# A vision tower with a retrieval feed-forward: the two parts put into one program, and the first gates of both halves put ahead of the exponentials

### What does this kernel compute?

```python
h = layernorm-patches(x) @ lin_w + ...                     # tokens, 64 images x 37 rows, 256 wide
h = h + attention(layernorm(h))                             # 16 heads of 16
z = layernorm(h)
sim = einsum('btphn,hkpn->pbthk', (z @ Wq)..., keys)        # 4 heads, 2 x 64 keys
sc, ix = top_k(sim, 8); all = sc[0][..., :, None] + sc[1][..., None, :]
scores, pk = top_k(all, 8)                                  # 8 of 1024 experts for each head
w = silu(z . down_embed[idx]) * softmax(scores)
out = h + silu(z @ Wg + bg) * (z @ Wu + bu) @ Wd + bd + w . up_embed[idx]
```

### What does the change do?

Both parts stand in one block: each engine goes on from A's loop to B's without a barrier. B's buffers are laid over those of A that are no longer in use by then (`room` gives its addresses back). TensorE transposes the second pair (tiles 2 and 3) in A's last body, into the PSUM bank of the similarities and not into that of the expert products. B's tiles 4 and 5 are loaded, and `up` with them, in A's last bodies. On ScalarE the rounding of `wd` moves behind the copy of the first similarities, and the order of B's start is new: tile 0's exponentials come behind the gates and the SiLUs of both halves of the first pair, where before they stood between them and the next `ups`. VectorE chooses tile 0's best pairs ahead of A's last residual. The loops behind that start keep their order.

```diff
         def hfT_bank(p):
-            return ps_e[:, 0, :] if p else ps_m
+            return ps_e[:, 0, :] if p >= 2 else ps_m

         def transpose_pair(pe, p):
...
-            if p:
+            if p == 1:
+                pe.wait_ge(q["sims_ready"], 1)
+            elif p:
                 pe.wait_ge(q["silu_ready"], 2 * p - 1)
...
+        def room(*tensors):
+            with ExitStack() as stack:
+                return [stack.enter_context(nc.sbuf_tensor(name, shape, dt)) for name, shape, dt in tensors]
...
 # SyncE
+                    if has(0) and not has(1):
+                        sp.wait_ge(h1_stored[0], 16 * 4)
+                        sp.wait_ge(h1_stored[1], 16 * 3)
+                        load_h(4)
+                        load_h(5)
+                        sp.wait_ge(wide_lo, 1)
+                        sp.dma_start(up[:, :, :], I["up"]).then_inc(w_b3, 16)
...
 # VectorE, in A's last body, and behind A's loop
+                    if has(-1) and not has(0):
+                        top_keys(dve, 0)
+                        top_pairs(dve, 0)
+                        best_pairs(dve, 0)
+                        relative(dve, 0)
                     if has(-1):
                         residual(*tile_at(j, u, -1))
...
-                    if has(-1) and not has(0):
-                        low_wide(3, wd_lo, wd, wd_hi)
...
-                stats(dve, 4)
-                aggregate_f(dve, 4)
-                mlp(0)
-                split_hid(0)
-                split_hfT(dve, 1)
-                for t in range(-1, NB + 1):
+                for v in (4, 5):
+                    stats(dve, v)
+                    aggregate_f(dve, v)
+                split_hfT(dve, 1)
+                pair_sums(0, 0)
+                low_wide(3, wd_lo, wd, wd_hi)
+                mlp(0)
+                split_hid(0)
+                pair_sums(0, 1)
+                mlp(1)
+                head_sums(0)
+                log_sum_exp(0)
+                split_hid(1)
+                for n in range(PH):
+                    pick(0, n)
+                rest_of(0)
+                for t in range(NB + 1):
...
 # ScalarE, behind A's loop
-                act.preload_act_table_set("silu_and_others")
-                expert_silu(0)
-                norm_f(act, 2)
-                norm_f(act, 3)
-                ups(0)
-                gates(0)
-                ups(1)
-                round_hfT(act, 1)
-                round_hid(0)
-                for t in range(-1, NB - 1):
+                norm_f(act, 2)
+                norm_f(act, 3)
+                round_wide(wd_hi, wd)
+                act.preload_act_table_set("silu_and_others")
+                expert_silu(0)
+                ups(0)
+                round_hfT(act, 1)
+                gates(0)
+                ups(1)
+                round_hid(0)
+                gates(1)
+                expert_silu(1)
+                round_hid(1)
+                act.preload_act_table_set("natural_log_exp_and_others")
+                exp_best(0)
+                norm_f(act, 4)
+                norm_f(act, 5)
+                log_sums(0)
+                shares(0, 0)
+                shares(0, 1)
+                ups(2)
+                shares(0, 2)
+                shares(0, 3)
+                act.preload_act_table_set("silu_and_others")
+                for t in range(NB - 1):
...
 # TensorE
                     pe.wait_ge(wide_lo, 3)
                     ups_product(pe, 0)
+                    transpose_pair(pe, 1)
                     project_o(*last)
                     gates_product(pe, 0)
...
-                    if t % 2 and (t + 3) // 2 < NP:
+                    if t >= 1 and t % 2 and (t + 3) // 2 < NP:
                         transpose_pair(pe, (t + 3) // 2)
```

More of the change, by code:

```diff
@@ new lines, in vit_tower @@
+        xin, xT, xT_hi, xT_lo = room(
+            ("xin", [C, 2, PD], F32), ("xT", [128, 2, KP, C], F32),
+            ("xT_hi", [128, KP, C], F32R), ("xT_lo", [128, KP, C], F32R))
+        gate = sb("gate", [128, HM, PW])
+        upp = sb("upp", [128, HM, PW])
+        epair = sb("epair", [128, 2, XR, NK])
+        spare("room_x", 512)
+        wu, wg = room(("wu", [128, KD, F], F32), ("wg", [128, KD, F], F32))
+        pair = sb("pair", [128, PH, XR, NK])
+        (down,) = room(("down", [128, KD, NE], F32))
@@ new lines, in vit_tower @@
+        coef = sb("coef", [128, 2, 2, NE])
+        hid_hi = sb("hid_hi", [128, 2, KF, PW], F32R)
+        hid_lo = sb("hid_lo", [128, 2, KF, PW], F32R)
+        wT = sb("wT", [128, NE // 128, 128])
+        hr = sb("hr", [128, 2, D])
+        bd = sb("bd", [128, D])
+        erel = sb("erel", [128, PH, T8])
+        zsum = sb("zsum", [128, PH])
+        log_z = sb("log_z", [128, PH])
+        picked = sb("picked", [128, PH])
+        picked_sum = sb("picked_sum", [128, 1])
+        heads_one = sb("heads_one", [128, 1])
@@ new lines, in rows_at @@
+        def rows_at(t):
+            return N - 128 if t == NB - 1 else t * 128
+        x_loaded = [ctx.enter_context(nc.semaphore(f"x_loaded{u}")) for u in (0, 1)]
+        xT_loaded = [ctx.enter_context(nc.semaphore(f"xT_loaded{u}")) for u in (0, 1)]
+        st1_ready = sem("st1_ready")
+        mv1_ready = sem("mv1_ready")
+        st2_ready = sem("st2_ready")
+        mv2_ready = sem("mv2_ready")
+        st3_ready = sem("st3_ready")
+        mv3_ready = sem("mv3_ready")
+        ve_ready = [ctx.enter_context(nc.semaphore(f"ve_ready{k}")) for k in range(3)]
@@ new lines, in vit_tower @@
+        rstd1_ready = sem("rstd1_ready")
+        mr_ready = sem("mr_ready")
+        off_ready = sem("off_ready")
+        colsum_ready = sem("colsum_ready")
+        rstd2_ready = sem("rstd2_ready")
+        rstd3_ready = sem("rstd3_ready")
+        xT_hi_ready = sem("xT_hi_ready")
+        xT_ready = sem("xT_ready")
+        lin_ps = sem("lin_ps")
+        y_ready = sem("y_ready")
+        negmu3_ready = sem("negmu3_ready")
+        shift3_ready = sem("shift3_ready")
+        yw_ready = sem("yw_ready")
@@ new lines, in vit_tower @@
+        h_ready = sem("h_ready")
+        hb_ready = sem("hb_ready")
+        hn_ready = sem("hn_ready")
+        hnT_ps = sem("hnT_ps")
+        hnT_ready = sem("hnT_ready")
+        k_ps = sem("k_ps")
+        q_ps = sem("q_ps")
+        v_ps = sem("v_ps")
+        k_ready = sem("k_ready")
+        q_ready = sem("q_ready")
+        mask_zero = sem("mask_zero")
+        bqe_ready = sem("bqe_ready")
+        v_ready = sem("v_ready")
+        s_ps = sem("s_ps")
+        max_ready = sem("max_ready")
@@ L470, in vit_tower @@
+        diag_ready = sem("diag_ready")
+        st_ps = sem("st_ps")
+        p_ready = sem("p_ready")
+        pv_ps = sem("pv_ps")
+        rden_ready = sem("rden_ready")
+        oT_ready = sem("oT_ready")
+        wo_ps = sem("wo_ps")
+        h1_ready = sem("h1_ready")
+        stored = [sem("stored0"), sem("stored1")]
+        hr_loaded = [sem("hr_loaded0"), sem("hr_loaded1")]
+        with ExitStack() as ca:
             block = ca.enter_context(nc.Block())
@@ L550, in _, with load_residual, store_result @@
                 steps(sp, body, NA, 4, 1)
+                def load_residual(t):
+                    if t >= 2:
+                        sp.wait_ge(stored[t % 2], 16 * (t // 2))
+                    sp.dma_start(hr[:, t % 2, :],
+                                 h1_dram[rows_at(t):rows_at(t) + 128, :]).then_inc(hr_loaded[t % 2], 16)
+                def store_result(t):
+                    sp.wait_ge(q["res_ready"], t + 1)
+                    new = N - (NB - 1) * 128 if t == NB - 1 else 128
+                    sp.dma_start(out[rows_at(t) + 128 - new:rows_at(t) + 128, :],
+                                 hr[128 - new:128, t % 2, :]).then_inc(stored[t % 2], 16)
+                sp.dma_start(bd[:, :], I["bd"].to_broadcast([128, D])).then_inc(w_b3, 16)
+                for u in (0, 1):
+                    sp.wait_ge(h1_stored[u], 16 * ((NA + 1 - u) // 2))
+                for t in range(-1, NB + 1):
+                    if t + 7 < NB:
+                        load_h(t + 7)
+                    if t >= 1:
+                        store_result(t - 1)
+                    if 0 <= t + 1 < NB:
+                        load_residual(t + 1)
+                for u in (0, 1):
+                    sp.wait_ge(stored[u], 16 * ((NB + 1 - u) // 2))
             @block.gpsimd
@@ L635, in _, with add_heads, add_bias, add_halves @@
                 steps(pool, body, NA, 3, 1)
+                def add_heads(t, half, done):
+                    n = 2 * half + 1
+                    if half == 0:
+                        pool.wait_ge(q["picked_ready"], PH * t + n + 1)
+                    else:
+                        pool.wait_ge(q["rest_ready"], t + 1)
+                    pool.dma_start(coef[:, t % 2, half, :], pair[:, n, :, :].rearrange("p a b -> p (a b)"),
+                                   accum_op=ALU.add).then_inc(done, 16)
+                def add_bias(t):
```

(186 more changed lines are left out.)

395 lines of the change are left out of this document (37 added, 358 removed).

### What does the profiler show before the change?

One profiled execution on the slowest core, in us unless ns is written; L12 is line 12 of the kernel. 1 busy time (PEld: TensorE's weight loads), 2 busy tenths in 40 slices (PEclk: granted clock), 3 DMA queues, 4 the chain that ended last, 5 costly groups with the idle time before them and its releaser, 6 DMA issues.

```text
span 647.0 us, 16241 instructions
## 1 busy us (share of the span) xinstructions
PE 608.0 (94%) x6184; PEld 547.0 (85%) x6184; DVE 548.9 (85%) x1104; ACT 393.2 (61%) x700; POOL 256.6 (40%) x448
## 2 busy tenths in 40 slices
PE   5699999999999999796869999999999999999997
PEld 2578888888888887686869999999999999999986
DVE  5868888888888888742799999999999999999993
ACT  2443635444453636525688887777777888777760
POOL 1457565666657565721033222333233222321220
PEclk9789999999999999988879999999999999999999
DMA  8771221313122111003055555555655555455550
GB/s 243 230 260 52 58 96 50 99 50 94 55 64 85 53 54 42 14 9 125 10 97 107 123 120 113 106 115 120 123 123 114 107 106 106 99 106 115 114 114 13
DMA packets 28234, 62.82 MB, mean 97 GB/s; under 512 B 3769, under 2 KB 14569, under 8 KB 27545
## 3 DMA queue, kind: packets, MB, share of 16 engines
q0 software_dynamic: 7776, 28.32, 23.2%
q1 hardware_dynamic: 19528, 33.49, 16.4%
q10 hardware_dynamic: 880, 0.36, 0.2%
HBM read 28.97 MB, written 4.85 MB: 52 GB/s over the span
## 4 chain that ended last, share of the span: by engine, by line
PE 48%; ACT 2%; DVE 2%; DMA 1%; issue 1%; SPq 0%; ACTq 0%; DVEq 0%
PE ps_o L1530 9%; PE ps_s L223 5%; PE ps_s L222 5%; PE ps_s L221 5%; PE ps_s L1519 3%; PE ps_o L1496 3%; PE ps_o L1498 3%; PE ps_o L1497 3%; PE ps_yl L221 3%; PE ps_yl L222 3%; PE ps_yl L223 3%; PE ps_x L269 1%; PE ps_x L270 1%; PE ps_x L271 1%; DMA hx<-h_dram 1%
## 5 line engine op out<-in xcount | busy, mean ns | idle before, releaser
L1245 POOL DMA_DIRECT2D coef<-pair x36 | 31.1, 865 | 183.1 <-DVE pair L1317 141.0
L1448 ACT ACTIVATE epair<-pair,neg_lse 128x1024 f32<-128x1024 f32 x76 | 85.5, 1149 | 21.5 <-DVE coef L1317 16.1
L611 POOL TENSOR_TENSOR diag<-nident,mx 112x448 bf16<-112x448 f32 x88 | 85.1, 990 | 32.3 <-DVE mx L717 32.3
L1304 DVE TENSOR_TENSOR pair<-sims 128x2048 f32<-128x2048 f32 x38 | 86.8, 2283 | 0.0
L913 ACT ACTIVATE kT<-ps_x,bk 128x112 f32<-128x112 f32 x44 | 13.2, 351 | 102.3 <-PE ps_x L1057 102.3
L1530 PE MATMUL ps_o<-up,wT 128*128 128x256 f32 x288 | 65.2, 379 | 0.0
L1530 PEld LDWEIGHTS ps_o<-up,wT 128*128 128x128 f32 x288 | 53.4, 190 | 6.5
L221 PE MATMUL ps_s<-hfT_hi,wu_lo 128*128 128x256 f32 (+1 forms) x160 | 48.6, 304 | 5.6 <-ACT upp L1420 5.2
L717 DVE TENSOR_REDUCE mx<-ps_s 112x4 f32<-112x448 f32 x88 | 49.9, 610 | 2.7 <-PE ps_s L1008 1.2
L1317 DVE SCALAR_TENSOR_TENSOR coef<-pair,best,epair 128x1024 f32<-128x1024 f32 x38 | 48.6, 1278 | 1.0
L221 PE MATMUL ps_yl<-hfT_hi,down_lo 128*128 128x256 f32 (+1 forms) x160 | 47.2, 295 | 2.0 <-DVE hfT_lo L295 2.0
(11 more groups left out here) (178 smaller groups left out, 1952.7 us busy)
## 6 DMA issues: line engine op xcount, KB each, us to landing
coef<-pair POOLq DMA_DIRECT2D x36, 512.0 KB, 5.2
coef<-coef POOLq DMA_DIRECT2D x18, 512.0 KB, 4.6
xT<-in_xT SPq DMA_DIRECT2D x22, 336.0 KB, 4.5
xin<-in_x SPq DMA_DIRECT2D x22, 336.0 KB, 4.7
hx<-h_dram SPq DMA_DIRECT2D x19, 128.0 KB, 2.3
hr<-h_dram SPq DMA_DIRECT2D x19, 128.0 KB, 2.0
h_dram<-h SPq DMA_DIRECT2D x21, 111.0 KB
out<-hr SPq DMA_DIRECT2D x18, 128.0 KB, 2.9
```

The lines of the kernel that those rows point to most:

```text
L611: pool.tensor_tensor(diag[0:C, heads, :], nident[:, :].unsqueeze(1).to_broadcast([C, HB, C]), mx[:, heads].unsqueeze(2).to_broadcast([C, H ...
L1245: pool.dma_start(coef[:, t % 2, half, :], pair[:, n, :, :].rearrange("p a b -> p (a b)"), accum_op=ALU.add).then_inc(done, 16)
L1304: dve.tensor_tensor(pair[:, heads, :, :], sims[:, t % 2, 0, heads, 0:XR].unsqueeze(3).to_broadcast([128, 2, XR, NK]), sims[:, t % 2, 1, he ...
L1448: act.activation(epair[:, n % 2, :, :], pair[:, n, :, :], ACT.Exp, bias=neg_lse[:, n:n + 1]).then_inc(q["epair_ready"], 1)
```

### How long did it take before?

| | |
|---|---|
| time, median of 3 runs | 649.31 us (645.46 to 649.64) |
| profiled execution, its own time | 649.03 us |
| profiled execution, span | 647.0 us |
| granted TensorE clock, mean | 0.974 of full speed |
| TensorE matmuls busy | 608.0 us (94%) |
| VectorE busy | 548.9 us (85%) |
| ScalarE busy | 393.2 us (61%) |
| GpSimd busy | 256.6 us (40%) |

### What happened to the run time?

The edit saved 1.2% of the run time.

The changed kernel takes 639.77 us (median of 4 runs, 638.73 to 640.66) against 648.3 us for the kernel before (4 runs, 645.46 to 649.64). The ratio is 0.9877, with a 95% interval of 0.9843 to 0.9911: 1.2% faster.

What follows compares the result with a forecast made beforehand. It priced TensorE's handover idle time: 7.2 us of waits, 3 us of clock and a third wait of 5.4 instead of 5.9 us gave 10.7 us; 9.3 was taken, from 649.3 to 640.0 us, range 635.5 to 645.0.

Steps and rivals of the forecast that it cites:

- TensorE's first two waits: At the handover, TensorE's idle stretches of 5.2 us (after the barrier) and 2.0 us were to go, 7.2 us.
- 3 us come back from the clock: At the handover, TensorE runs at half clock for a while after idling; an estimated 3 us was to come back.
- The third wait: TensorE's last idle stretch at the handover, before the third pair's transposes, was to stay at 5.4 us instead of 5.9.
- TensorE gains 10.7 us: TensorE was to stand about 10.7 us earlier after the handover; 9.3 us was taken, as busy VectorE can hold it back.
- about 8 us by adding up their operations: VectorE and ScalarE, operations added up to tile 1's similarities, were to gain about 8 us, less than TensorE.
- VectorE's lump of work: Pair sums, `wd` split and four picks could grow the third wait by 7.2 us: about 649 us; within 1%: 0.20.

### Why was the prediction right?

The prediction was 640.0 us (635.5 to 645.0), the measurement 639.77 us. Its mechanism held, but its sum was kept on the wrong engine. That it came within 0.2 us is luck: the gain was forecast 0.8 us too large (9.3 us, measured 8.5), and the time that it was taken from was 1.0 us too high (649.3 us, measured 648.3).

**The cause of the 8.5 us is that VectorE and ScalarE start the second part earlier.** Where the first part hands over to the second, from the first gate/up product to the first expert output on TensorE (the handover), the kernel takes 50.04 instead of 58.26 us, 8.2 us less. VectorE's first product of gate and up starts 4.7 us earlier in it (10.85 instead of 15.56 us), and from there on it is 3.5 us shorter (39.2 instead of 42.7 us). Behind the handover it is 0.5 us longer (289.1 and 289.6 us to the start of the last such output). Three parts of the change carry it (a pair is two tiles of 128 rows that go through the second part together; the barrier is the point between the two parts where all engines met before):

- No wait of ScalarE for TensorE's last product of the first part. With that one wait put back the handover took 55.76 us and the kernel 646.4 us, so it is worth 5.7 us.
- The second pair's transposes inside the first part. With them put back it took 52.45 us and 643.0 us: 2.4 us.
- The loads of tiles 4 and 5, and of `up`, inside the first part. Issued behind its last store, they took the whole gain away: 59.74 us and 650.3 us, with no barrier in the kernel. The early load is worth this only together with the rest. The old kernel with tile 4 alone loaded early took 56.94 us, 1.3 us less than before, and these 1.3 us came from TensorE's clock in a later product; executions at the same mean granted clock (0.976) took as long as the kernel before (647.6 and 647.7 us). There ScalarE waited next for a product of TensorE that was late by the barrier as well.

The parts don't add up: they stand in one chain, and each is worth what the others leave.

VectorE's new order, by itself, was worth 0.5 us of the handover, a net of 2.4 us gained by what it does early and 2.0 us lost by the split of `wd` ahead of the first product; the kernel with the old order took 641.8 us, 2.0 us more, but in its profiled execution 1.9 us lay ahead of the handover, where the same instructions ran.

Point by point:

- *TensorE's first two waits, 7.2 us, go.* Right: neither is in the new trace.
- *3 us come back from the clock.* Right in size: the same 321 matmuls were busy for 45.3 us at a mean granted clock of 0.88 and then for 42.2 us at 0.97. Before, the clock stood at its lower level (1.2 GHz) after each of three idle stretches; after, only behind one.
- *The third wait stays at 5.4 us, as the third pair's transposes now wait for a SiLU.* Right in kind, 0.7 us too large: the transposes waited 3.3 us for that SiLU, and the `ups` product ahead of them 1.4 us, 4.7 us in all.
- *TensorE gains 10.7 us, of which 1.4 are lost to VectorE.* Mis-sized: the 1.4 us were 3.1. TensorE was given two new waits for VectorE, 1.6 us for the third pair's split and 1.5 us for the first expert weights, and its idle time fell by 5.2 us (13.1 to 7.9). With 3.1 us from the clock that makes 8.3 us, against 9.3 forecast.
- *VectorE and ScalarE gain less, about 8 us by adding up their operations.* Right, and the better sum: the handover lost 8.2 us. The prediction had it and went for a value between the two.
- *The failing step is the accounting, not the outcome: TensorE's idle time was taken as the price.* In the new handover the chain that ends last has no piece of TensorE for 45 us. With VectorE's split of `wd` moved behind its first product, and TensorE's work untouched, the handover fell from 50.04 to 48.07 us. From that product on it took 39.2 us in the changed kernel, in this one, in the one with ScalarE's wait and in the one with the late loads, with TensorE idle for 6.1 to 14.1 us of the handover. With the late loads TensorE had no wait where its 5.2 us had stood, and was idle for 14.1 us all the same.
- *Not slower, unless VectorE's lump of work makes the third wait grow by 7.2 us.* It shrank to 3.3 us, but the lump did cost: the split of `wd` ahead of the first product held the chain for 2.0 us.
- *Overlooked: the load.* In the trace before, VectorE's 8.4 us of waiting for tile 4 was as long as ScalarE's wait at the barrier, and the prediction had no term for it. The change loads it early, so the forecast took no harm; with the loads left late the merged kernel gained nothing (650.3 us).

The Trainium skill (Perfetto Trace Analysis, "Optimization Strategies" of DMA performance) says to optimise, when the matmul engine idles, the engines that block the critical path. The move of the split of `wd` agrees: 2.0 us with no change on TensorE.

What stays open: the profiled pair differs by 10.1 us of span, 2.4 of them ahead of the handover. Over the eight kernels the handover starts between 285.4 and 288.6 us, the two earliest with a mean clock of 0.90 in the first 50 us and the others with 0.86. Why the length of the first part varies was not tried. The kernel before by itself took 645.0 to 650.4 us over 23 executions, with mean granted clocks of 0.979 to 0.974; what sets that clock in one execution is open.

### What carries over to other kernels?

Where two stages meet, follow the chain that ends last through that stretch alone, and price a change by the engines on it; idle time of the busiest engine only moves to its next operand if another engine sets the pace. An instruction that all variants share cuts such a chain into pieces that can be compared: here the piece behind it was 39.2 us in four kernels, which told what their edits moved. Merging two blocks pays through what can be started early (a load, a table, a transpose), so list what each engine's first instruction of the new stage waits for: an in-order engine is held by its first late operand, and work put behind that operand makes it dearer (with late loads, 6.1 us from the tile's statistics to the first product, against 0.6 us in the old order). Work without a near consumer belongs where its engine is idle anyway, not ahead of the chain.

### What did the runs show of the hardware that was not expected?

- A load of 128 KB issued 0.5 us behind one of 1 MB landed after 6.9 us (before), where the median of this kernel's loads of that tile was 2.3 us. The Trainium skill (DMA: Bandwidth & Descriptors, "Anatomy of one DMA — SWDGE (gpsimd) path") gives a fit of 2.0 us plus bytes over 436 GB/s for one transfer on another issue path; an estimate from that page is 2.3 us for 128 KB. The median agrees, the one beside the 1 MB does not.
- In the new handover VectorE's product took 2.05 us at 317.28 us, where the median of that operation is 1.22 us, just as GpSimd added the bias to the residual:

```profile
317.18 1.05 POOL L702 TENSOR_TENSOR hr<-hr,bd 128x256 f32<-128x256 f32 x1
317.28 2.05 DVE L953 TENSOR_TENSOR gate<-gate,upp 128x1024 f32<-128x1024 f32 x1 [0.98 <-ACT gate L1194]
```

  It stands on the chain, so some 0.8 us of the gain seem to be given back there; in the kernel before, that product took 1.23 us and the addition came 2.3 us after its start. The Trainium skill (SBUF — State Buffer, "Who interferes with whom") says that a VectorE instruction with two inputs in SBUF contends with a GpSimd instruction that reads SBUF, and that the later of the two waits. This trace agrees: the addition ends 0.95 us after the product's start, and the product is 0.83 us longer. In the kernel with VectorE's old order the product started 0.24 us after the addition instead of 0.10, and was 0.68 us longer (1.90 us), which fits too. No run here moved the addition away.
